# A four-layer graph network on one core: POOL takes over every gather, and the first norm is split so that the table begins behind 16 tiles

**Profile.** One profiled execution on the slowest core, in us unless ns is written; L12 is line 12 of the kernel. 1 busy time (PEld: TensorE's weight loads), 2 busy tenths in 40 slices (PEclk: granted clock), 3 DMA queues, 4 the chain that ended last, 5 costly groups with the idle time before them and its releaser, 6 DMA issues. The chain is left out here.

```text
span 6081.4 us, 102745 instructions
## 1 busy us (share of the span) xinstructions
PE 4619.4 (76%) x25343; PEld 3081.0 (51%) x25344; DVE 2617.5 (43%) x6122; ACT 1486.8 (24%) x2924; POOL 3168.2 (52%) x3357
## 2 busy tenths in 40 slices
PE   6555555555555468888888788888899999999999
PEld 3444444444444445555555555555554544444444
DVE  7666666666666654444444444444422310000000
ACT  5211111111111143343343333333211211110000
POOL 3677777777777757777777777777000000000000
PEclk9555555555555578888888888888799999999999
DMA  7333333323333334444444444443355456566565
GB/s 243 99 96 96 96 96 96 92 82 94 96 96 96 96 114 128 136 126 136 137 126 136 135 127 136 127 136 113 131 155 159 147 182 198 189 198 199 190 206 160
DMA packets 448826, 821.00 MB, mean 135 GB/s; under 512 B 235376, under 2 KB 259491, under 8 KB 432533
## 3 DMA queue, kind: packets, MB, share of 16 engines
q1 hardware_dynamic: 316738, 516.78, 26.1%
q0 software_dynamic: 111856, 215.78, 13.5%
q10 hardware_dynamic: 20140, 87.27, 3.9%
HBM read 702.73 MB, written 117.41 MB: 135 GB/s over the span
## 5 line engine op out<-in xcount | busy, mean ns | idle before, releaser
L1536 POOL DMA_INDIRECT parts<-scratch_table,parts x1604 | 1527.1, 952 | 494.5 <-issue 478.8
L1030 POOL DMA_INDIRECT parts<-scratch_table,parts x1572 | 1483.1, 943 | 479.1 <-issue 478.8
L195 PE MATMUL e_win<-parts 128*128 128x64 f32 x3232 | 783.4, 424 | 965.0 <-DMA parts<-scratch_table,parts 919.1
L195 PEld LDWEIGHTS e_win<-parts 128*128 128x128 f32 x3232 | 720.4, 328 | 1034.1 <-issue 957.0
L1921 PE MATMUL p3S<-ring,parts 128*128 128x512 bf16 (+1 forms) x5733 | 1179.1, 368 | 22.5 <-DMA ring<-scratch_counts 16.6
L1921 PEld LDWEIGHTS p3S<-ring,parts 128*128 128x128 bf16 x5733 | 544.0, 98 | 644.4 <-issue 31.4
L1653 DVE TENSOR_TENSOR parts<-e_p,parts 128x512 f32<-128x512 f32 x404 | 279.2, 691 | 1141.9 <-PE e_p L1589 841.0
L195 PEld LDWEIGHTS e_win<-e_onehot,e_msg 128*128 128x128 f32 x3232 | 469.4, 209 | 242.6 <-issue 214.0
L1569 PE MATMUL e_p<-h,we 64*128 64x512 f32 x808 | 281.9, 780 | 354.1 <-DMA h<-in_edge_T 343.7
L232 DVE TENSOR_SCALAR parts<-e_iota,dst_rel,weight 128x64 f32<-128x64 f32 x1616 | 444.0, 337 | 240.3 <-issue 239.4
L1576 PE MATMUL e_p<-parts,we 128*128 128x512 f32 x808 | 513.4, 722 | 3.1 <-DVE parts L1660 2.9
(11 more groups left out here) (265 smaller groups left out, 4286.6 us busy)
## 6 DMA issues: line engine op xcount, KB each, us to landing
ring<-scratch_counts SPq DMA_DIRECT2D x336, 896.0 KB, 4.6
h<-in_time_rows SPq DMA_DIRECT2D x101, 1024.0 KB
h<-in_edge_T SPq DMA_DIRECT2D x101, 512.0 KB
parts<-scratch_table,parts POOLq DMA_INDIRECT x3176
scratch_table<-scratch_table SPq DMA_DIRECT2D x3072, 0.5 KB
scratch_counts<-h ACTq DMA_DIRECT2D x12, 3136.0 KB
scratch_counts<-type_mem ACTq DMA_DIRECT2D x12, 3136.0 KB
scratch_table<-type_mem SPq DMA_DIRECT2D x33, 512.0 KB, 2.8
```

Of the source, the lines that this page charges most:

```text
L195: last = nc.tensor.matmul(win[:, 0:W], rows[:, j, :], onehot[:, j, :], start=(j == 0), stop=(j == J - 1))
L1030: pool.indirect_dma_start(rows[:, half * NB + b, j, :], None, A["table0"], bass.IndirectOffsetOnAxis(ap=indices[:, b * J + j:b * J + j + 1 ...
L1536: pool.indirect_dma_start(rows[:, half * NB + b, j, :], None, A["table1"], bass.IndirectOffsetOnAxis(ap=staged[:, half, b * J + j:b * J + ...
```

**Timings so far.**

| item | value |
| --- | --- |
| median of 3 runs | 6085.53 us |
| profiled execution, own time | 6083.22 us |
| its span in the trace | 6081.4 us |
| granted TensorE clock, mean | 0.779 |
| TensorE busy | 4619.4 us (76%) |
| POOL busy | 3168.2 us (52%) |
| VectorE busy | 2617.5 us (43%) |
| ScalarE busy | 1486.8 us (24%) |
| layer 0's gathers start | 172.4 us |
| layer 1's gathers start, last starts | 2231.4 us, 4246.1 us |

**Reference program.**

```python
h = relu(layernorm(x))                                   # before each layer
# layer 0: a product per relation, gated, weighted per edge, summed at the destination
h_all = einsum('nd,rdf->nrf', h, weight)                 # 8 relations: the "table", 6250 x 8 rows
gate_all = einsum('nd,rdo->nro', h, gate_weight)[..., 0]
msg = h_all[src, rel] * norm * sigmoid(gate_all[src, rel])[:, None]
x = x + relu(segment_sum(msg, dst))
# layer 1: an MLP over each edge's own features and the row of its source node
ef = (relu(edge_attr @ We1 + be1) @ We2 + be2) * sigmoid(ts @ Wt + bt)
msg = relu(concatenate([h[src], ef], 1) @ Wn1 + bn1) @ Wn2 + bn2
x = x + segment_sum(msg, dst) + h
# layer 2: messages by edge type, then a GRU cell; layer 3: three graph convolutions
```

**Patch.** POOL issues all 1616 gathers of either layer in straight code. Layer 0 takes its indices from the columns of `idx8`, which has been in SBUF already; layer 1 from `src_all`, a copy of all source indices that is loaded while layer 1's table is made. Staging, the loop of POOL and the row-by-row gathers of SyncE go away; in layer 1 SyncE is left with the loads of edge features and times, which now wait only for the consumers of these.

In the setup x comes in three transfers. The mean is taken and subtracted per group of four tiles; ScalarE squares tile by tile and sums in the same instruction; variance, root and reciprocal are taken once for the first 16 tiles and once for the other 33; ScalarE scales and applies relu per tile. TensorE makes table tiles 0 to 13 before it transposes the edge words. ScalarE evicts the first five tiles whole, VectorE shares from the sixth. SyncE stores tiles 0 to 15, ScalarE those from 16 on. VectorE's steps for the edge lists stand behind other tiles than before (the diff leaves these moves out, but for the tiles `KEYS_AT` ahead of which the keys are made).

```diff
+        FIRST_QUADS = 4
+
+        def first_norm_tiles(part):
+            return slice(0, 4 * FIRST_QUADS) if part == 0 else slice(4 * FIRST_QUADS, NT)
...
+        def norm_center(dve, s, h, q):
+
+            at = slice(quad(q)[0], quad(q)[-1] + 1)
+            n = len(quad(q))
+            nc.vector.tensor_reduce(mean[:, at], x[:, at, :], AXX, ALU.add).then_inc(s["summed"], 1)
+            dve.wait_ge(s["summed"], q + 1)
+            nc.vector.scalar_tensor_tensor(h[:, at, :], mean[:, at].unsqueeze(2).to_broadcast([P, n, D]), -1.0 / D,
+                                           x[:, at, :], ALU.mult, ALU.add).then_inc(s["centered"], 1)
+
+        def norm_variance(dve, s, part):
+            at = first_norm_tiles(part)
+            dve.wait_ge(s["squared"], QUADS if part else FIRST_QUADS)
+            nc.vector.tensor_scalar(var[:, at], ssq[:, at], 1.0 / D, EPS, ALU.mult, ALU.add).then_inc(s["var"], 1)
+
+        def norm_factor(dve, s, part):
+            at = first_norm_tiles(part)
+            dve.wait_ge(s["std"], part + 1)
+            nc.vector.reciprocal(rstd[:, at], std[:, at]).then_inc(s["rstd"], 1)
+
+        def norm_squares(act, s, h, q):
+            act.wait_ge(s["centered"], q + 1)
+            if q >= 2:
+                act.wait_ge(s["squared"], q - 1)
+            for i, t in enumerate(quad(q)):
+                last = nc.scalar.activation(square[:, q % 2, i, :], h[:, t, :], ACT.Square, accum_out=ssq[:, t:t + 1])
+            last.then_inc(s["squared"], 1)
+
+        def norm_root(act, s, part):
+            at = first_norm_tiles(part)
+            act.wait_ge(s["var"], part + 1)
+            nc.scalar.activation(std[:, at], var[:, at], ACT.Sqrt).then_inc(s["std"], 1)
+
+        def norm_scale(act, s, h, t):
+            if t % (4 * FIRST_QUADS) == 0 and t <= 4 * FIRST_QUADS:
+                act.wait_ge(s["rstd"], 2 if t else 1)
+            nc.scalar.activation(h[:, t, :], h[:, t, :], ACT.Relu, scale=rstd[:, t:t + 1]).then_inc(s["h"], 1)
...
+        KEYS_AT = (29, 32, 34, 36, 39, 41, 44)
+        OWN = 5
+        BY_SP = 16
...
+                    by_tile = A["x"].rearrange("(t p) d -> p t d", p=P)
+                    sp.dma_start(x[:, 2 * FIRST_QUADS:4 * FIRST_QUADS, :],
+                                 by_tile[:, 2 * FIRST_QUADS:4 * FIRST_QUADS, :]).then_inc(s_x_of[0], 16)
...
-                    store(0, 11)
+                    store(0, BY_SP)
...
+                    act.dma_start(x[:, 0:2 * FIRST_QUADS, :], by_tile[:, 0:2 * FIRST_QUADS, :]).then_inc(s_x_of[0], 16)
+                    act.dma_start(w0[:, :].rearrange("p (r d) -> p r d", r=R), A["w0"].rearrange("r k d -> k r d")).then_inc(s_w0, 16)
+                    with nc.allow_non_contiguous_dma(reason="1024 gate weights, once"):
+                        act.dma_start(g0[:, :], A["g0"].rearrange("r k a -> k (r a)")).then_inc(s_w0, 16)
+                    act.dma_start(x[:, 4 * FIRST_QUADS:NT, :], by_tile[:, 4 * FIRST_QUADS:NT, :]).then_inc(s_x_of[1], 16)
...
-                    norm_scalar(act, norm0, h)
+                    for q in range(FIRST_QUADS):
+                        norm_squares(act, norm0, h, q)
+                    norm_root(act, norm0, 0)
+                    for t in range(4):
+                        norm_scale(act, norm0, h, t)
...
+                                if u < OWN:
+                                    for r in range(R // 2):
+                                        last = nc.scalar.activation(out[u % 3][:, r, :], pW[:, 2 * (u % 2), r * D:(r + 1) * D],
+                                                                    ACT.Copy, scale=gate[:, u % 2, r:r + 1])
+                                    last.then_inc(s_out, 1)
...
+                            if t - 3 >= BY_SP:
+                                u = t - 3
+                                act.wait_ge(s_out, u + 1)
+                                act.wait_ge(s_out_b, u + 1)
+                                act.dma_start(A["table0"][u * P * R:(u + 1) * P * R, :].rearrange("(p r) d -> p (r d)", r=R),
+                                              out[u % 3].rearrange("p r d -> p (r d)")).then_inc(s_store[u % 3], 16)
...
-                    step(0, 11)
+                    for t in range(4 * FIRST_QUADS):
+                        step(t, t + 1)
+                        if t + 4 < 4 * FIRST_QUADS:
+                            norm_scale(act, norm0, h, t + 4)
+                        if OWN <= t < OWN + QUADS - FIRST_QUADS:
+                            norm_squares(act, norm0, h, FIRST_QUADS + t - OWN)
+                        if t == OWN + QUADS - FIRST_QUADS:
+                            norm_root(act, norm0, 1)
+                            for k in range(4):
+                                norm_scale(act, norm0, h, 4 * FIRST_QUADS + k)
+                        if t >= 14:
+                            turned_rows(2 * (t - 14))
+                    for t in range(4 * FIRST_QUADS, 24):
+                        step(t, t + 1)
+                        for k in range(2):
+                            u = 4 * FIRST_QUADS + 4 + 2 * (t - 4 * FIRST_QUADS) + k
+                            norm_scale(act, norm0, h, u)
+                        b = 2 * (t - 14)
...
-                    pe.wait_ge(s_w, 48)
-                    step(0, 8)
+                    pe.wait_ge(s_w0, 32)
+                    step(0, 14)
...
+                    dve.wait_ge(s_x_of[0], 32)
+                    for q in range(FIRST_QUADS):
+                        norm_center(dve, norm0, h, q)
...
-                    norm_vector(dve, norm0, h, between=behind_norm)
-
+                    dve.wait_ge(s_x_of[1], 16)
+                    for q in range(FIRST_QUADS, QUADS):
+                        norm_center(dve, norm0, h, q)
+                        gates(OWN + q - FIRST_QUADS, OWN + q - FIRST_QUADS + 1)
+                    norm_variance(dve, norm0, 1)
+                    norm_factor(dve, norm0, 1)
+                    gates(OWN + QUADS - FIRST_QUADS, 18)
...
-                    def own_gather(o, column):
-
-                        load_row(column, row_in)
-                        sp.wait_ge(row_in, 16 * o + 16)
-                        sp.sem_inc(s["begun"], 1)
...
-                            for j in range(J - fewer if b == NB - 1 else J):
-                                pool.indirect_dma_start(
-                                    rows[:, half * NB + b, j, :], None, A["table0"],
-                                    bass.IndirectOffsetOnAxis(ap=indices[:, b * J + j:b * J + j + 1], axis=0),
-                                ).then_inc(rows0_in[half * NB + b], 16)
-                    one_round(0, 0, 0, first=True)
-                    one_round(1, 1, 0, first=True)
-                    with pool.Fori(0, GATHERS) as o:
-                        for m in range(4):
-                            one_round(0, 8 * o + 2 * m + 2, 4 * o + m + 1)
-                            one_round(1, 8 * o + 2 * m + 3, 4 * o + m + 1, fewer=m // 3)
-                    for r in range(8 * GATHERS + 2, ROUNDS):
-                        one_round(r % 2, r, r // 2)
+                    for c in range(NC):
+                        pool.wait_ge(s["chunk_done"], c + 1)
+                        for j in range(J):
+                            pool.indirect_dma_start(
+                                rows[:, c % (2 * NB), j, :], None, A["table0"],
+                                bass.IndirectOffsetOnAxis(ap=idx8[:, c * J + j:c * J + j + 1], axis=0),
+                            ).then_inc(rows0_in[c % (2 * NB)], 16)
...
+        src_all = sbuf(w_l1, "src_all", [P, COLS], I32)
...
+                for r in range(2, ROUNDS):
+                    sp.wait_ge(s["p1"], (r - 1) * NB)
+                    sp.wait_ge(s["tw"], (r - 1) * NB)
+                    load(r % 2, r)
...
+                for c in range(NC):
+                    if c >= 2 * NB:
+                        pool.wait_ge(s["z"], c - (2 * NB - 1))
+                    for j in range(J):
+                        pool.indirect_dma_start(
+                            rows[:, c % (2 * NB), j, :], None, A["table1"],
+                            bass.IndirectOffsetOnAxis(ap=src_all[:, c * J + j:c * J + j + 1], axis=0),
+                        ).then_inc(rows1_in[c % (2 * NB)], 16)
...
```

More of the change, by code:

```diff
@@ L293, in gathers @@
             return passes[-1]
[L295 to L300, removed]
         def window_meta(eng, meta, regs, first_chunk):
@@ L443, in _ @@
                                      A["dst_rows"].rearrange("(p k) e -> p (k e)", k=NB)[1:ROUNDS, 0:1]).then_inc(s_next, 16)
[L444 to L448, removed]
                     def store(first, end):
@@ L491, in _, with turned_rows @@
                 def _(act):
+                    by_tile = A["x"].rearrange("(t p) d -> p t d", p=P)
+                    act.dma_start(x[:, 0:2 * FIRST_QUADS, :], by_tile[:, 0:2 * FIRST_QUADS, :]).then_inc(s_x_of[0], 16)
[3 more added lines that the diff above has]
```

(94 more changed lines are left out.)

236 lines of the change are left out of this document (68 added, 168 removed).

**Forecast.** The prediction took POOL's gathers to pace both edge phases: 6085.5 us plus 30 for 24 more gathers, minus 15 for a shorter setup, gives 6100, put at 6098 us as some ScalarE work may hide; range 6078 to 6110.

**Effect.** Run time went up by 0.69%.

The changed kernel takes 6127.31 us at the median of 8 runs (6121.14 to 6129.03), against 6084.94 us of the kernel before beside it (8 runs, 6079.48 to 6088.69). The ratio is 1.0069, with a 95% interval of 1.0058 to 1.008: slower by 42 us. The forecast was 6098 us, at most 6110 us.

The account below looks back on a forecast made before the run.

Parts of the forecast that it names:

- The main cause: Edge phases of layers 0 and 1: 12 more POOL gathers each, at 1.248 and 1.260 us, cost 30 us more.
- The step that no simpler form would shorten the period: POOL's gathers: fixed columns without staging already take the same 944 ns at the median as staged ones, so no gain.
- The step that failed: Setup before layer 0's gathers: the table ends near 150 us instead of about 166 us, a gain of 15 us.
- The start: Setup: sixteen tiles of x arrive early, so the first product can start near 20 us, freeing at most 32 us.
- The pace of the first 24 tiles: Setup's table: ScalarE's added work slows them to 2.7 to 3.0 us instead of 2.33, giving back 9 to 16 us.
- The tiles from 24 on: Rest of the setup's 49-tile table: no loss was forecast for them; the old pace was 2.33 us a tile.
- TensorE's idle time from 29 to 52 us was time to be won: Setup: TensorE idled through 40 to 50 us before the table; an earlier start was to free at most 32 us.

**Why the prediction was wrong.**

**The main cause was foreseen, in mechanism and size.** The change made the kernel slower by 42 us, and 30 us of that are 24 gathers, 12 in each layer, that SyncE had made beside POOL and POOL now makes itself. POOL paces both edge phases: 1.248 us a gather in layer 0 and 1.257 us in layer 1, before and after, with almost nothing but issue between two gathers. With the new edge phases alone the kernel took 28.7 us more; with those 24 gathers left out, and all else of the change in place, it took 31.4 us less than the changed kernel, each against the kernel before timed beside it. The forecast was 30 us.

In the kernel before the median gather has 944 ns in layer 0 and in layer 1, though the DMA engines' share is about 0.32 in the one and 0.43 in the other. The Trainium skill, "Perfetto Trace Analysis", section "Summary: the profiler window per engine type", says that for DMA issued in software the reported window is the generation of descriptors and hides the data's movement. The trace is in line with that.

**The step that no simpler form would shorten the period was right.** The first 32 gathers of the kernel before already read fixed columns, at 944 ns; straight code kept that.

**The step that failed is the setup: forecast 15 us earlier, measured 11.6 us later.** With the new setup alone the kernel took 14.2 us more. The table began 25.1 us earlier and then took 36.5 us more from its first tile to its last. Three terms of the sum were off.

- The start. The first product was put near 20 us, as x arrives early, for up to 32 us; it came at 29.3 us, and the table began 25.1 us earlier. x did arrive: VectorE took the mean of the first tiles from 10.1 us. But ScalarE's first square came at 20.8 us, since its own sequencer was issuing loads until then, and TensorE's first transpose at 27.9 us. The timeline of the changed kernel:

```profile
6.78 5.24 ACTq L532 DMA_DIRECT2D x<-in_x  x1
10.09 0.69 DVE L154 TENSOR_REDUCE mean<-x 128x4 f32<-128x512 f32 x1 [9.95 <-DMA x<-in_x]
...
12.06 6.89 ACTq L533 DMA_DIRECT2D idx<-in_rel_cols  x1
...
18.98 0.46 ACTq L534 DMA_DIRECT2D weight<-in_weight_cols  x1
19.47 1.28 ACT L174 ACT_TABLE_LOAD   x1 [12.72 <-issue]
20.76 0.31 ACT L174 ACTIVATE square<-h 128x128 f32<-128x128 f32 x1
```

The kernel before shows the same, where its loads hold ScalarE until 22.8 us:

```profile
2.32 16.05 ACTq L494 DMA_DIRECT2D acc<-in_w  x1
...
22.83 1.28 ACT L501 ACT_TABLE_LOAD   x1 [21.48 <-issue]
```

- The pace of the first 24 tiles. It was put at 2.7 to 3.0 us a tile, 9 to 16 us lost, and was 3.19 (76.6 us instead of 57.1, 19.5 us lost). Counted by the windows up to 210 us, ScalarE is busy 121.6 us instead of 100.5. In the kernel before, square and relu of seven tiles take 0.93 us each, 0.27 us a tile; now a square with its sum takes 0.29 us and scale with relu 0.43 us, about 0.7 us a tile, and they stand between the steps that TensorE waits for. Leaving out 24 squares brought tiles 5 to 13 from 28.2 to 24.3 us, and the first gather 5.0 us forward. By the Trainium skill, "ScalarE: Activation LUTs", section "What ACT_TABLE_LOAD costs", an activation on 128 partitions with immediate scale and bias takes 186 ns plus 0.833 ns an element, each per-partition operand 93 ns more, and neighbours overlap by 93 ns; an estimate by it is 0.93 us for seven tiles and 0.39 us for one tile with a scale. The traces agree for the first, with 0.93 us, and nearly for the second, with 0.39 us at the least and 0.43 us at the median. The forecast also left out that TensorE's 26 transposes of edge words (the edges' sources and destinations), which the kernel before makes ahead of the table, now stand behind tile 13. Eight of them start 0.11 us apart, which makes an estimated 2.8 us for all, and TensorE waits 1.8 us for ScalarE among them.
- The tiles from 24 on. The forecast silently gave them their old pace (2.15 us a tile there in the kernel before, 2.33 over the whole table). They took 68.8 us instead of 51.7, so 17 us were lost where none was expected. Behind tile 29 TensorE waited 5.4 us for the keys, numbers that VectorE makes from rows of the edge table (all edges' sources and destinations, which SyncE stores for POOL to fetch), because POOL could fetch these rows only at 115.6 us (82.1 us before). Two things came late: SyncE now stores the edge table behind 16 tiles of the product table, and VectorE has the positions to fetch from at 104.1 us (81.1 us before). With the edge table stored earlier the fetch came at 112.8 us and waited for these positions, made at 111.8 us there.

Under the last two stands a premise that held only in part: that TensorE's idle time from 29 to 52 us was time to be won, at a price of 9 to 16 us for the work of the others. In that stretch of the kernel before, the DMA engines carried the edge table, and ScalarE and VectorE took the norm of all tiles in large instructions. This window of the kernel before shows it (length, busy of PE, PEld, DVE, ACT, POOL, granted clock, DMA share, GB/s):

```profile
29.00:52.00 23.00, 0.25 (x2) 0.01 (x1) 18.52 (x18) 14.38 (x18) 16.98 (x15) 0.56 0.82 213
```

VectorE was busy 18.5 of 23 us and the DMA share was 0.82. The new order starts the table into that work, which then comes up inside it. Moving the edge table's stores shows this best. In the changed kernel they go out from 95 to 104 us, and the DMA share is 1.02 from 99 to 107 us. With the edge words transposed from tile 8 on and the stores issued behind tile 12, VectorE waited up to 8.3 us for a store of the product table behind them (9.5 us with ScalarE relieved as well); with the stores issued ahead of the table, tiles 0 to 5 took 20.4 us instead of 14.2. The first gather came at 183.5 and 184.0 us in these two kernels, as in the changed one (184.0 us).

**What stays open** is how the rest divides. With the edge table first and ScalarE relieved of most of its norm work behind the first 16 tiles, the first gather came at 176.7 us, 7.3 us earlier than in the changed kernel and 4.3 us later than in the kernel before; 29.0 of the 36.5 us of lost pace were still there. The traces point to the order of VectorE's edge work (its positions for POOL come 23 us later than before) and to keys packed into the last third (2.46 us a tile there, 2.15 before), but no run took these away by themselves, and the edge table's transfers were only moved, never taken out.

**What to carry to other kernels.**

Where an engine paces a phase by the number of its instructions, a small share of them on an idle queue is worth its full period each; taking it back for simpler code costs the same again. Before a stage is started earlier into another engine's idle time, ask what the others and the DMA engines do in that time: here a start 25 us earlier came with 36 us lost in pace. Splitting few large activations into one per tile multiplies their fixed cost, and puts it on the chain between tiles.

**What the runs showed of the hardware.**

- A gather of 128 rows from POOL has a slice of 0.94 us and 0.30 us of issue behind it, and this period of 1.248 us was the same in a loop with staged indices, in straight code with 1616 columns, and beside DMA shares of 0.28 to 0.33 in layer 0 (windows of 152 us). The slice isn't fixed: from 34 to 40 us of the kernel before, at a DMA share of 1.15, three gathers of the setup took 1.70 us each, again with 0.30 us behind them.
- An issue of a transfer can hold its engine for microseconds, and a busy DMA side alone doesn't explain it: in the first 20 us of the changed kernel, at a DMA share of 0.82 to 1.08, single issues of ScalarE took 4.5, 5.2 and 6.9 us, but at 101 and 106 us, at a share of 1.02, its table stores were issued in 0.33 us each, while one of SyncE's edge table stores held SyncE for 4.6 us (from 99.5 us). Nor does the form of the transfer alone: the load of the weights (`acc<-in_w`), the same in both kernels, held ScalarE for 0.70 us in the changed kernel, where 0.5 MB of x stands ahead of it in the queue, and for 16.05 us in the kernel before, where all of x (3.2 MB) and 0.8 MB of relations do. That it is the backlog of the engine's own queue wasn't tried by itself.
- A square with a sum is two entries in ScalarE's timeline, 0.31 us and 0.19 us, but follows its neighbour at 0.29 us, the step at which evictions of 128x128 with a scale follow each other (1.15 us for four).
